# Inverting attention's row sums through DRAM, loading the first head pair by chunk, second buffers in the overlapped projection, and 59 expert tiles

**Profile.** The page is one execution under the profiler, slowest core; times in us unless marked ns, Lnnn a source line. Parts: engine busy times, 40 slices in busy tenths (PEclk is TensorE's granted clock), DMA queues, the critical chain, the costliest instruction groups (busy, mean ns, idle before and its releaser), DMA issues.

```text
span 2497.5 us, 52107 instructions
## 1 busy us (share of the span) xinstructions
PE 2265.3 (91%) x18912; PEld 1342.6 (54%) x18912; DVE 2120.3 (85%) x3295; ACT 1774.9 (71%) x3423; POOL 446.4 (18%) x314
## 2 busy tenths in 40 slices
PE   7779999999999899999999998753999999999992
PEld 4333333333333333333333333643999999999992
DVE  5679999889999989999789982763898898988995
ACT  2148888668888768887578887113878888788871
POOL 6540000000000000000210000373222222222222
PEclk9889999789999979998689999655999999999996
DMA  7331122022102222220211200246445554555325
GB/s 245 92 99 24 19 35 32 6 32 35 32 11 36 31 73 36 32 36 6 31 20 22 34 8 14 83 143 200 121 121 141 170 128 121 137 133 164 59 50 149
DMA packets 111086, 185.01 MB, mean 74 GB/s; under 512 B 24272, under 2 KB 83792, under 8 KB 101712
## 3 DMA queue, kind: packets, MB, share of 16 engines
q1 hardware_dynamic: 88848, 153.35, 23.9%
q0 software_dynamic: 21888, 28.72, 6.1%
q10 hardware_dynamic: 192, 0.79, 0.2%
HBM read 191.72 MB, written 58.17 MB: 100 GB/s over the span
## 4 chain that ended last, share of the span: by engine, by line
PE 55%; DVE 33%; POOL 4%; issue 3%; ACT 2%; DMA 2%; SPq 0%; POOLq 0%; ACTq 0%; DVEq 0%
DVE mpart L1098 24%; PE ring L876 14%; PE ring L733 12%; PE pv_bank L749 11%; PE ring L857 7%; PE pv_bank L857 7%; POOL slots L629 3%; DVE mpart L1101 2%; DVE mpart L1102 2%; DVE den L1089 2%; PE ring L842 1%; PE ring L658 1%; ACT part L959 1%; ACT probs L974 1%; DVE products L1057 1%
## 5 line engine op out<-in xcount | busy, mean ns | idle before, releaser
L974 ACT ACTIVATE probs<-ring 128x512 f32<-128x512 f32 x2048 | 1112.3, 595 | 270.3 <-PE ring L733 154.3
L1098 DVE TENSOR_REDUCE mpart<-ring 128x2 f32<-128x1024 f32 x883 | 1071.0, 1222 | 99.8 <-PE ring L711 96.2
L733 PE MATMUL ring<-kq 50*128 50x512 f32 x2048 | 781.3, 462 | 46.2 <-DVE mpart L1098 24.9
L711 PE MATMUL ring<-kq 48*128 48x512 f32 x2048 | 775.2, 465 | 15.4 <-DMA kq<-turned 10.8
L749 PE MATMUL pv_bank<-probs,v_all 128*32 128x256 f32 x8192 | 685.2, 408 | 6.0 <-ACT part L959 5.9
L733 PEld LDWEIGHTS ring<-kq 50*128 50x128 f32 x2048 | 316.8, 193 | 499.9 <-DVE mpart L1098 309.1
L876 PE MATMUL ring<-x_r,w_r 128*128 128x256 f32 x2880 | 403.1, 287 | 5.9 <-DVE w_r L1256 4.4
L876 PEld LDWEIGHTS ring<-x_r,w_r 128*128 128x128 f32 x2880 | 370.5, 194 | 6.5 <-issue 4.6
L749 PEld LDWEIGHTS pv_bank<-probs,v_all 128*32 128x32 f32 x8192 | 164.5, 110 | 388.6 <-issue 221.8
L1018 ACT ACTIVATE arena<-ring,bup_sb 128x256 f32<-128x256 f32 x480 | 247.2, 515 | 132.4 <-PE ring L876 130.3
L711 PEld LDWEIGHTS ring<-kq 48*128 48x128 f32 x2048 | 315.6, 194 | 35.4 <-DVE mpart L1098 18.6
(11 more groups left out here) (141 smaller groups left out, 1537.6 us busy)
## 6 DMA issues: line engine op xcount, KB each, us to landing
v_all<-w_exp SPq DMA_DIRECT2D x120, 1024.0 KB
kq<-turned SPq DMA_DIRECT2D x186, 128.0 KB, 6.0
turned<-stage SPq DMA_DIRECT2D x32, 512.0 KB, 3.7
arena<-slots SPq DMA_DIRECT2D x60, 264.0 KB, 3.1
bdn_sb<-b_exp SPq DMA_DIRECT2D x60, 128.0 KB, 2.1
arena<-x_t SPq DMA_DIRECT2D x8, 512.0 KB, 8.9
attn<-part SPq DMA_DIRECT2D x128, 32.0 KB, 2.3
den<-part SPq DMA_DIRECT2D x128, 32.0 KB, 2.5
```

What stands on the lines that cost most here:

```text
L711: last = nc.tensor.matmul(dst, kq[rows, p % 2, 0, q_at:q_at + P], kq[rows, p % 2, 1, k_at:k_at + QC], start=True, stop=True)
L733: nc.tensor.matmul(dst, kq[rows, p % 2, 1, kt * P:(kt + 1) * P], kq[rows, p % 2, 0, q_at:q_at + QC], start=True, stop=True).then_inc(s_afu ...
L974: nc.scalar.activation(probs[:, g % 4, i, :], bank, ACT.Exp, scale=float(1.0 / np.sqrt(HD))).then_inc(s_aread, 1)
L1098: nc.vector.tensor_reduce(two, ring[:, low:high + 1, :], X, ALU.max).then_inc(s_wread, 1)
```

**Starting point.**

- time, median of 3: 2510.5 us (2509.84 to 2520.3)
- the profiled execution's own time: 2499.28 us
- its span: 2497.5 us
- TensorE busy: 2265.3 us, 91%
- VectorE busy: 2120.3 us, 85%
- ScalarE busy: 1774.9 us, 71%
- GpSimd busy: 446.4 us, 18%
- mean granted TensorE clock: 0.922 of full speed

**Computes.**

```python
# B, S, D = 2, 2048, 256; 16 heads of 16; 12 experts, top 3, hidden 1024; all float32
q, k, v = proj(wq, bq), proj(wk, bk), proj(wv, bv)
q = q * cos + rotate_half(q) * sin
k = k * cos + rotate_half(k) * sin
attn = softmax(einsum('bhqd,bhkd->bhqk', q, k) / sqrt(16))
x = layernorm(x + merge_heads(attn @ v) @ wo.T + bo)
topw, sel = top_k(x @ Wg, 3); topw = softmax(topw)
y = sum over the 3 chosen experts e of topw_e * (gelu(x @ Wup[e] + bup[e]) @ Wdown[e] + bdown[e])
out = layernorm(x + y)
```

**Patch.**

- Row sums: of each half's sums only one row a head (not 16 equal ones) is placed, in DRAM. For each piece the 8x1024 sums are loaded as 128x64, inverted by one reciprocal, written to DRAM, and spread to 16 partitions a head by eight DMAs. VectorE's two reciprocals of 128x512 for each of eight pieces become one of 128x64. It comes half a pair later than before.
- First pair: its rows are loaded by chunks of 512 columns as each chunk is written, in 48 DMAs where there were 12, from the queues of SyncE and ScalarE. In the first four chunks GpSimd, not VectorE, makes the low part of the keys.
- Overlapped projection: the rotation's intermediates have two buffers by chunk, and the row of maxima of half 0 is sent before the last chunk is written, not after it.
- Expert tiles: the loop runs over 59 tiles, the bound that the formula gives, where it was rounded up to 60.

```diff
 NTILE = (TOP * B * S + E * (ST - 1)) // ST
-NTILE += NTILE % 2
+assert NTILE % 2
 CAP = B * S + ST
...
     qkd = nc.dram_tensor("turned", [2, 2, D, B * S], f32, kind="Internal").ap()
+    sd = nc.dram_tensor("sums", [2, 8, QH], f32, kind="Internal").ap()
+    rd = nc.dram_tensor("inverses", [2, 8, QH], f32, kind="Internal").ap()
     md = nc.dram_tensor("maxima", [2, 32, P], f32, kind="Internal").ap()
...
     bv_sb = sb("bv_sb", [P, 2])
+    second = sb("second", [P, 2, 2, QC])
+    csum = sb("csum", [P, 2, QH * 8 // P])
...
     turned = nc.alloc_sbuf_tensor_at("products", [P, 2, 4, QC], f32, offset=v_at + 4 * (NPAIR * TPB * HPP * VW + 2 * S))
+    halves = nc.alloc_sbuf_tensor_at("halves", [P, 2, 2, 2, QC], f32, offset=v_at + 4 * (NPAIR * TPB * HPP * VW + 2 * S))
     rot = nc.alloc_sbuf_tensor_at("rotated", [P, 2, 2, QC], f32, offset=v_at + 4 * (NPAIR * TPB * HPP * VW + 2 * S + 8 * QC))
...
+            def load_part(c):
+                sp.wait_ge(s_out2[0], 32 * (c + 1))
+                for h, r in ((h, r) for h in range(HPP) for r in range(3)):
+                    dst, src = pair_rows(0, 0, h, r)
+                    sp.dma_start(dst[:, c * QC:(c + 1) * QC], src[:, c * QC:(c + 1) * QC]).then_inc(s_kq[0], 16)
+            sp.wait_ge(s_kones, 2)
             for c in range(NCB):
                 written(c, 0)
+                if c:
+                    load_part(c - 1)
                 written(c, 1)
-            for c in range(NCB, NCB + 2):
-                sp.wait_ge(s_pvv, 4 * (c - NCB + 1))
-                load_x(c)
-            for o in range(2):
-                sp.wait_ge(s_out2[o], 32 * NCB)
-            sp.wait_ge(s_kones, 2)
-            for h, r in ((h, r) for h in range(HPP) for r in range(3)):
-                dst, src = pair_rows(0, 0, h, r)
-                sp.dma_start(dst, src).then_inc(s_kq[0], 16)
-            for c in range(NCB + 2, NC):
+            sp.wait_ge(s_pvv, 4)
+            load_x(NCB)
+            load_part(NCB - 1)
+            for c in range(NCB + 1, NC):
                 sp.wait_ge(s_pvv, 4 * (c - NCB + 1))
...
             for c in range(NCB, NC):
+                if c == NC - 1:
+                    max_rows_out(0)
                 written(c, 0)
                 written(c, 1)
-                if c == NC - 1:
-                    max_rows_out(0)
             for o in range(2):
...
                 m = hp // 4
-                k = 4 * b + 2 * m + qh
                 sp.wait_ge(s_pve, half + 1)
...
                     sp.wait_ge(s_rot, 4 * NC)
-                if hp % 4 == 0 and k >= 2:
-                    sp.wait_ge(s_norm, k - 1)
+                    sp.wait_ge(s_lo[0], NC)
+                    sp.wait_ge(s_lo[1], NC)
                 for i in range(4):
                     h, c = divmod(i, 2)
-                    row = HD * ((HPP * hp + h) % 8)
-                    sp.dma_start(attn[row:row + HD, m, S * b + QH * qh + QC * c:S * b + QH * qh + QC * (c + 1)],
+                    head = (HPP * hp + h) % 8
+                    sp.dma_start(attn[HD * head:HD * (head + 1), m, S * b + QH * qh + QC * c:S * b + QH * qh + QC * (c + 1)],
                                  part[32 * i:32 * i + HD, :]).then_inc(s_od, 16)
-                    sp.dma_start(den[row:row + HD, qh, QC * c:QC * (c + 1)],
-                                 part[32 * i + HD:32 * i + 2 * HD, :]).then_inc(s_od, 16)
+                    sp.dma_start(sd[qh, head:head + 1, QC * c:QC * (c + 1)], part[32 * i + HD:32 * i + HD + 1, :]).then_inc(s_od, 16)
+            def sums_in(k):
+                sp.wait_ge(s_od, 128 * (piece_half(k) + 1))
+                sp.dma_start(csum[:, k % 2], sd[k % 2].rearrange("h (p j) -> (h p) j", p=HD)).then_inc(s_cs, 16)
+            def inverses_in(k):
+                sp.wait_ge(s_rden, k + 1)
+                sp.dma_start(rd[k % 2].rearrange("h (p j) -> (h p) j", p=HD), csum[:, k % 2]).then_inc(s_rd, 16)
+                sp.wait_ge(s_rd, 16 * (k + 1))
+                if k >= 2:
+                    sp.wait_ge(s_scaled, k - 1)
+                for head in range(8):
+                    sp.dma_start(den[HD * head:HD * (head + 1), k % 2, :], rd[k % 2, head:head + 1].to_broadcast([HD, QH])).then_inc(s_den[k % 2], 16)
+            by_half = {piece_half(k): k for k in range(8)}
             for half in range(NHALF_ALL):
...
                     place(half - 1)
+                if half - 2 in by_half:
+                    inverses_in(by_half[half - 2])
                 if half == NHALF_ALL // 2 + 1:
...
                     max_rows_out(half + 1)
+                if half - 1 in by_half:
+                    sums_in(by_half[half - 1])
+            inverses_in(6)
             place(NHALF_ALL - 1)
+            sums_in(7)
+            inverses_in(7)
             for dst, src in ((wo_sb, w_o), (wg_sb, w_gate)):
...
                     pool.wait_ge(s_lo[o], c)
-                if c >= NCB:
-                    cols = slice(QC * (c % NCB), QC * (c % NCB + 1))
-                    pool.wait_ge(s_bev, 2 * (c - NCB) + o + 1)
-                    nc.gpsimd.tensor_tensor(turned[:, o, 1], rot[:, o, 1], cos_sb[:, 1, cols], ALU.mult).then_inc(s_pmul, 1)
-                    nc.gpsimd.tensor_tensor(turned[:, o, 2], rot[:, o, 1], cos_sb[:, 0, cols], ALU.mult).then_inc(s_pmul, 1)
-                    pool.wait_ge(s_pmul, 2 * (2 * (c - NCB) + o + 1))
-                nc.gpsimd.tensor_tensor(rot[:, o, 0], turned[:, o, 0], turned[:, o, 1], ALU.subtract).then_inc(s_rot, 1)
-                nc.gpsimd.tensor_tensor(rot[:, o, 1], turned[:, o, 2], turned[:, o, 3], ALU.add).then_inc(s_rot, 1)
+                if c < NCB:
+                    nc.gpsimd.tensor_tensor(rot[:, o, 0], turned[:, o, 0], turned[:, o, 1], ALU.subtract).then_inc(s_rot, 1)
+                    nc.gpsimd.tensor_tensor(rot[:, o, 1], turned[:, o, 2], turned[:, o, 3], ALU.add).then_inc(s_rot, 1)
+                    return
+                cols = slice(QC * (c % NCB), QC * (c % NCB + 1))
+                pool.wait_ge(s_bev, 2 * (c - NCB) + o + 1)
+                nc.gpsimd.tensor_tensor(rot[:, o, 0], second[:, c % 2, o], cos_sb[:, 1, cols], ALU.mult).then_inc(s_pmul, 1)
+                nc.gpsimd.tensor_tensor(rot[:, o, 1], second[:, c % 2, o], cos_sb[:, 0, cols], ALU.mult).then_inc(s_pmul, 1)
+                pool.wait_ge(s_pmul, 2 * (2 * (c - NCB) + o + 1))
+                nc.gpsimd.tensor_tensor(rot[:, o, 0], halves[:, c % 2, o, 0], rot[:, o, 0], ALU.subtract).then_inc(s_rot, 1)
+                nc.gpsimd.tensor_tensor(rot[:, o, 1], rot[:, o, 1], halves[:, c % 2, o, 1], ALU.add).then_inc(s_rot, 1)
...
                 rotated(c, 0)
-                if c > NCB:
+                if c not in (0, NCB):
                     low(c - 1, 1)
                 rotated(c, 1)
+                if c == NCB - 1:
+                    low(c, 1)
                 if c >= NCB:
...
             for k in range(6):
-                pool.wait_ge(s_rden, 2 * (k + 1))
+                pool.wait_ge(s_den[k % 2], 128 * (k // 2 + 1))
                 nc.gpsimd.tensor_tensor(piece_at(k), piece_at(k), den[:, k % 2, :], ALU.mult).then_inc(s_scaled, 1)
...
-                    pe.wait_ge(s_kq[p % 2], 16 * 12 * (p // 2 + 1))
+                    pe.wait_ge(s_kq[p % 2], 16 * 12 * (p // 2 + 1 + (NCB - 1) * (p % 2 == 0)))
                 dst = free_bank(event)
...
+            def load_part(c):
+                act.wait_ge(s_out2[1], 32 * (c + 1))
+                for h, r in ((h, r) for h in range(HPP) for r in range(3)):
+                    dst, src = pair_rows(0, 1, h, r)
+                    act.dma_start(dst[:, c * QC:(c + 1) * QC], src[:, c * QC:(c + 1) * QC]).then_inc(s_kq[0], 16)
+            act.wait_ge(s_kones, 2)
             for c in range(NCB):
                 high(c, 0)
-                if c < NCB - 1:
-                    high(c, 1)
-            for c in range(NCB):
+                if c == NCB - 1:
+                    for u in range(4):
+                        put_values(0, u, banks[4 + u][:, 0:D])
+                high(c, 1)
+                if c:
+                    load_part(c - 1)
+            for u in range(4):
+                put_values(1, u, banks[4 + u][:, 0:D])
+            load_part(NCB - 1)
+            for c in range(2, NCB):
                 for u in range(4):
                     put_values(c, u, banks[4 + u][:, 0:D])
-                if c == 0:
-                    high(NCB - 1, 1)
-                if c == 2:
-                    for o in range(2):
-                        act.wait_ge(s_out2[o], 32 * NCB)
-                    act.wait_ge(s_kones, 2)
-                    for h, r in ((h, r) for h in range(HPP) for r in range(3)):
-                        dst, src = pair_rows(0, 1, h, r)
-                        act.dma_start(dst, src).then_inc(s_kq[0], 16)
...
                     act.wait_ge(s_pb, 2 * c + o + 1)
-                    act.wait_ge(s_lo[o], c)
```

(81 more changed lines are left out.)

**Estimate beforehand.** The prediction took attention as bounded by VectorE and TensorE together. Its terms, 80 + 9 + 9 + 12 - 2 = 108 us less, gave 2402 us, between 2378 and 2440.

**After the run.** Run time went down by 4.1%.

The kernel takes 2407.6 us, median of 4 (2402.16 to 2409.17), where the kernel before took 2510.17 us, median of 4 on that chip (2502.03 to 2520.3). The ratio is 0.9586, 95% interval 0.9547 to 0.9624: 102.6 us less. The profiled execution took 2408.94 us, its span is 2407.0 us, and the mean granted clock is 0.945, up from 0.922.

What follows compares the result with a forecast made beforehand.

Steps and rivals of the forecast that it cites:

- 80 us in attention: Attention: 80 us gained as reciprocals an eighth as long nearly end the 90 us loss around the three groups.
- 40 of the 90 us of loss: Attention: 147 missing ScalarE instructions worth 90 us, 40 for the twelve reciprocals, 50 for starved TensorE falling to 1.2 GHz.
- the 5 us of the prediction: Attention: the reciprocals, an eighth as long, would take about 5 us in all.
- 10 of the 90 us kept back for GpSimd's additions: Attention near 1226 us: GpSimd's additions stay and may hold some low clock, so 80 of 90 us were taken.
- 9 us for the first pair's load by chunk: Before attention: of the first pair's load, exposed for 14.45 us, only a quarter remains; 9 us gained.
- the slower low part on GpSimd: First pair's load: a slower low part on GpSimd, subtracted in reaching the 9 us gain; no size of its own.
- 9 us for the row of maxima: Before attention: the 13.14 us wait for the row of maxima mostly goes; 9 us gained.
- 12 us for one expert tile: Expert tiles: one tile takes 20 ScalarE instructions, 12.6 us, all on TensorE's path; 12 us gained.
- 2 us lost at attention's end: Attention's end: 6.58 us of reciprocals give way to three more DMA trips and a short reciprocal; 2 us lost.
- the terms of the front: Before attention: the gains of 9 us for the first pair's load and 9 us for the row of maxima.

**Why the prediction was right, and where its steps missed.**

**The main cause.** The kernel before ran twelve VectorE reciprocals of 128x512, 3.34 us each, inside attention, in three groups. VectorE has no room there (busy 239 of 246 us in undisturbed stretches), so TensorE ran dry, and the granted clock fell from 2.4 to 1.2 GHz (its mean was 0.79, 0.85 and 0.77 over the three groups). Reciprocals of 128x64, 0.54 us each, one a piece, leave the clock at 1.00 around the first two groups and 0.97 around the third. From the row maxima of half 1 to those of half 31 the kernel took 1305.4 us before and 1225.3 us after, with 1215 us the time at full clock. With the sums through DRAM alone it took 1229.9 us; with the twelve long reciprocals added to the kernel after, on data that nobody uses, 1315.8 us. Taking the long reciprocals out and putting them back both show it.

**80 us in attention, as the long reciprocals and the low clock behind them go: right in size (80.1 us), its split wrong.** The prediction gave 40 of the 90 us of loss to the reciprocals' own time and 50 to the clock. With each piece's two reciprocals cut into sixteen of 128x64, the same divisions take more of VectorE (96 of 0.54 us in attention, 52 us, or 44 us by their pitch of 0.46, against 39 us for twelve at a pitch of 3.26), and the stretch took 1245.8 us: at most 30.8 us of loss where the kernel before had 90.4. The clock stayed at 1.00 around the first two groups. So VectorE's time as such accounts for 31 us at most, and some 60 us hang on the stall's length and the clock that falls behind it. The kernel before shows the same from TensorE's side: over the three groups, 410 us, it was idle for 31.5 us where 6.5 are usual (246 - 242.08 in 246 us), so that 25 us of the 90 are idle time, and the other 65 us lie in time in which it was busy; by the mean clocks it ran at 1.2 GHz for some 164 of the 410 us. The short reciprocals that remain take 6 x 0.54 = 3.2 us, not the 5 us of the prediction, and the halves in which they stand are 0.6 to 0.7 us longer for each group. The Trainium skill, "TensorE: Matmul & The Clock Gate", section "HAM oscillation — how this bites in real kernels", tells of waits for DMA after which TensorE is throttled again and its next work starts slow. The trace agrees for waits that VectorE causes: in the kernel before TensorE was busy 8.71 of 13 us at the first two long reciprocals, and for the next 20 us it ran at 1.2 GHz.

**10 of the 90 us kept back for GpSimd's additions: right in size (10.3 us are left above 1215), by another path.** The prediction took the additions as a cost that stays. In the kernel before they began at 1240.62 us, 2.9 us behind the start of VectorE's small subtraction of 128x16 after a row of maxima, which took its usual 0.18 us; what they cost there can't be told apart from the two long reciprocals just ahead. Since the inversion now comes half a pair later, they begin 4.7 us before such a subtraction, which takes 4.43 us beside them, and TensorE is idle for 5.11 us. The low clock behind that varies: from the maxima of half 26 to those of half 27, where 40.5 us are usual (40.4 before), it took 47.9 us in the kernel after and 57.9 us in its second profile. So the new timing brought this stall in, and the size of the term came out right by luck.

**9 us for the first pair's load by chunk, of which only the last quarter would be waited for: missed, it gave nothing (the first score matmul came at 73.37 us, 72.38 before).** The load of 14.45 us did leave the path. But the prediction took all that ran beside the load as free. The last matmuls of the values, for two chunks, had run from 49.5 to 56.7 us, beside the store of the last chunk. Now those of one chunk begin at 57.25 us and those of the other at 65.58 us, behind that store, since ScalarE waits for it, issues six loads (2.7 us) and only then stores the values. Giving VectorE the key lows again made the last low part ready at 52.3 instead of 57.6 us and moved the first score matmul by 1.0 us only: the slower low part on GpSimd, the loss that the prediction named, was not the one that counted by itself. Of the 5.3 us, 2.5 went to SyncE, which issued six loads of the third chunk before the store of the last, and 1.0 to slower matmuls of the values (5.49 us, not 4.54). The order of work on ScalarE's and SyncE's queues was not changed in a run, so their shares are read from the traces.

**9 us for the row of maxima, sent before the last chunk is written: the wait went as forecast (13.14 to 0.56 us), the gain did not arrive in the trace.** Attention began 13.3 us earlier, and half 1's maxima came 0.5 us earlier. TensorE ran at 1.2 GHz until about 188 us, where before it was back at full clock by 171 us. With the row sent late again, attention began at 158.1 us and half 1's maxima came at 185.6 us, the same. In an execution of the kernel with long reciprocals added, whose front is the same, the clock was back at 158 us and the mark came at 174.5 us: there the whole gain was kept. The timed executions don't settle it either: with the row sent late the ratio was 0.9636 (0.9573 to 0.9699) against 0.9586, some 12 us slower by the two ratios, with intervals that overlap. What decides how long the clock stays low is not shown.

**12 us for one expert tile: right,** 12.5 us from the first expert matmul to the last addition of a bias.

**2 us lost at attention's end to three more transfers: right.** From the last matmul with the values to the first scatter it took 46.1 us instead of 43.7; two more transfers (1.77 and 1.49 us), a short reciprocal (0.56 us) and the issue of the DMAs that spread the inverses (3.6 us), behind which the load of `w_gate` waits, replace 6.58 us of reciprocals.

The forecast of 2402 us was 5.6 us off the measured 2407.6. The sum held because its largest term did, and by luck: the terms of the front, 18 us together, came to 0.5 us in the profiled execution, and the two profiled executions differ by 90.5 us where 108 were forecast. The medians differ by 102.6 us, since the profiled execution of the kernel before was quicker than all its timed ones, by 2.7 us or more; where those 12 us lie no trace shows.

**What to carry to other kernels.**

Where VectorE and TensorE are both nearly full, look at the longest single instruction that stands between TensorE and its free banks, not only at the total: twelve instructions of 3.3 us, 39 us together, cost 90 us here, most of it at the low clock that came behind them. Cutting such an instruction into short ones between the others recovered 60 of the stretch's 80 us here with no change of layout, and dividing each distinct sum once, spread over all partitions, recovered most of the rest. When a load leaves the critical path, list what ran beside it, for that becomes the path, and see which in-order queue now has to wait: here ScalarE's and SyncE's own loads stood before the values' stores and the last chunk's store.

**What the runs showed of the hardware that I had not expected.**

TensorE at 1.2 GHz and busy all the time came back to 2.4 GHz after very different times in programs that are the same up to there: at 158, 183 and 188 us with attention begun at about 145 us. The length also varied behind a stall of VectorE's of 4.42 or 4.43 us at the maxima of half 26: the half behind it took 47.9, 50.8, 54.6, 57.9 and 63.9 us in five executions of four kernels that are alike there, and 47.9 and 57.9 us are two executions of one of them.

A small VectorE instruction can be stretched by GpSimd. VectorE's timeline of the kernel after:

```profile
1203.46 4.43 DVE L1128 TENSOR_TENSOR nm<-nmax,nm 128x16 f32<-128x16 f32 x1
1207.81 2.34 DVE L1142 TENSOR_REDUCE mpart<-ring 128x2 f32<-128x1024 f32 x2
1210.37 1.22 DVE L1142 TENSOR_REDUCE mpart<-ring 128x2 f32<-128x1024 f32 x1 [0.21 <-PE ring L746]
```

and GpSimd's:

```profile
1198.78 18.08 POOL L657 TENSOR_TENSOR v_all<-v_all,bo_sb 128x2048 f32<-128x2048 f32 x4
```

The subtraction of 128x16 took 4.43 us, with a median of 0.18 us elsewhere, while GpSimd added over 128x2048, 4.52 us each. The reductions from PSUM beside it kept their 1.22 us. TensorE was idle for 5.11 us, the granted clock was 0.61 from 1208 to 1218 us, and the 7.4 us lost in this half are the largest rest of lost time in attention. The Trainium skill, "SBUF — State Buffer", section "SBUF: two separate sides", says that VectorE instructions with two SBUF inputs and GpSimd's share a pair of ports that one of them holds for its whole instruction; the trace agrees, with 4.43 us beside 4.52. Smaller pieces of GpSimd's additions, or additions begun at another moment, were not tried.
